# Edge and expert loop of a graph network: work of VectorE and ScalarE reordered, destination lookups with three bf16 parts side by side

### What does this kernel compute?

```python
h = (x_flat @ W_gat).reshape(M, HEADS, NUM_EXPERTS)           # 4 heads x 4 experts
a_src = (h * att_src).sum(-1)
a_dst = (h * att_dst).sum(-1)
e = jax.nn.leaky_relu(a_src[src] + a_dst[dst], negative_slope=0.2)
e_max = jax.ops.segment_max(e, dst, num_segments=M)
ee = jnp.exp(e - e_max[dst])
denom = jax.ops.segment_sum(ee, dst, num_segments=M)
alpha = ee / (denom[dst] + 1e-16)
msg = h[src] * alpha[:, :, None]
agg = jax.ops.segment_sum(msg, dst, num_segments=M)           # then layernorm, scores, top 2 gates
...
for ei in range(NUM_EXPERTS):
    hh = jax.nn.gelu(x @ W1[ei] + b1[ei], approximate=False)
    out = out + g[..., None] * (hh @ W2[ei] + b2[ei])
```

### What was edited?

VectorE adds up the step before at the start of a step, then makes the scores of the next step, and does one-hots, lookups, messages and splits for the next step in between the copies of the output tiles. ScalarE's exponential for the next step stands behind the fourth Gelu. The parts have two buffers. A destination lookup is one matmul of 24 columns a slot (three parts times eight values) in place of three accumulated ones of 8 columns, in a PSUM region that is not doubled any more, and a reduction on VectorE adds the three parts.

```diff
--- before.py
+++ after.py
@@ -1242,10 +1242,11 @@
                 ev = u("gat_ev", [P, 2 * STEP, HEADS])
                 ee = u("gat_ee", [P, 2 * STEP, HEADS])
                 msg = u("gat_msg", [P, STEP, TW])
-                parts = u("gat_parts", [P, STEP, PARTS, TW], bf16)
+                parts = u("gat_parts", [P, 2, STEP, PARTS, TW], bf16)
                 drow = u("gat_drow", [P, 2, STEP * P], bf16)
                 hot = u("gat_hot", [P, 2 * STEP, P], bf16)
                 hot_t = u("gat_hot_t", [P, 2 * STEP, P], bf16)
+                dst_now = u("gat_dst_now", [P, STEP, DW])
                 td_now = u("gat_td_now", [P, 2, PARTS, DW, STEP], bf16)
                 HN = GN // 2
                 src_sem = gathered[0:2 * STEP]
@@ -1267,7 +1268,7 @@
                     slot_sums = ps[:, 0:STEP * TW].rearrange("p (k w) -> p k w", w=TW)
                     half = lambda e: slice((e % 2) * STEP, (e % 2 + 1) * STEP)
                     tiles = lambda e: range((e % 2) * STEP, (e % 2 + 1) * STEP)
-                    dst_vals = lambda e: pd[:, (e % 2) * STEP * DW:(e % 2 + 1) * STEP * DW].rearrange("p (k w) -> p k w", w=DW)
+                    dst_parts = pd[:, 0:STEP * PARTS * DW].rearrange("p (k n) -> p k n", n=PARTS * DW)
 
                     @block.sync
                     def _(sp):
@@ -1310,23 +1311,29 @@
                         def put(e, at):
                             nc.scalar.copy(ix[:, half(e)], gat_src[:, bass.ds(at, STEP)]).then_inc(s_ix, 1)
 
+                        def weights(e, n):
+
+                            act.wait_ge(s_ev, n + 1)
+                            nc.scalar.activation(ee[:, half(e), :], ev[:, half(e), :], ACT.Exp).then_inc(s_ee, 1)
+
                         act.sem_inc(s_g, 1)
                         for e in range(2):
                             put(e, e * STEP)
+                        weights(0, 0)
 
                         def group(g, final):
                             for e in range(NE):
+                                n = g * NE + e
                                 act.wait_ge(s_y, g * (NE * GT) + (e * GT + 1))
                                 for m in range(KF):
                                     act.wait_ge(s_a, g * (NE * KF) + (e * KF + m + 1))
                                     nc.scalar.activation(hh[:, m, :].rearrange("p (n k) -> p n k", n=2), p1[:, m % 2, :, 0:HN],
                                                          ACT.Gelu, bias=b1[:, e, m:m + 1]).then_inc(s_g, 1)
-                                    if m == 0:
-                                        act.wait_ge(s_ev, g * NE + (e + 1))
-                                        nc.scalar.activation(ee[:, half(e), :], ev[:, half(e), :], ACT.Exp).then_inc(s_ee, 1)
                                     if m == 1 and not (final and e >= NE - 2):
-                                        act.wait_ge(s_msg, g * NE + (e + 1))
-                                        put(e, (g * NE + (e + 2)) * STEP)
+                                        act.wait_ge(s_msg, n + 1)
+                                        put(e, (n + 2) * STEP)
+                                if not (final and e == NE - 1):
+                                    weights(e + 1, n + 1)
 
                         with act.Fori(0, NG - 1) as g:
                             group(g, False)
@@ -1357,11 +1364,13 @@
                             dve.wait_ge(s_gd, n + 1)
                             for k in tiles(e):
                                 dve.wait_ge(src_sem[k], landed + base_of[k])
-                            V.tensor_tensor(ev[:, r, :], gs[:, r, 0:HEADS], dst_vals(e)[:, :, 0:HEADS], ALU.add)
+                            V.tensor_reduce(dst_now[:, :, :], dst_parts.rearrange("p k (q w) -> p k w q", q=PARTS), AX.X, ALU.add)
+                            dve.drain()
+                            V.tensor_tensor(ev[:, r, :], gs[:, r, 0:HEADS], dst_now[:, :, 0:HEADS], ALU.add)
                             dve.drain()
                             V.scalar_tensor_tensor(ev[:, r, :], ev[:, r, :], 0.2, ev[:, r, :], ALU.mult, ALU.max)
                             dve.drain()
-                            V.tensor_tensor(ev[:, r, :], ev[:, r, :], dst_vals(e)[:, :, HEADS:DW], ALU.subtract).then_inc(s_ev, 1)
+                            V.tensor_tensor(ev[:, r, :], ev[:, r, :], dst_now[:, :, HEADS:DW], ALU.subtract).then_inc(s_ev, 1)
 
                         def add_up(n, count):
 
@@ -1376,46 +1385,59 @@
                                     last = V.tensor_tensor(to, to, slot_sums[:, k, :], ALU.add)
                             last.then_inc(s_add, 1)
 
+                        def messages(e, n):
+
+                            r = half(e)
+                            dve.wait_ge(s_ee, n + 1)
+                            V.tensor_tensor(
+                                msg[:, :, 0:HK].rearrange("p t (h k) -> p t h k", k=NE),
+                                gs[:, r, HEADS:TW].rearrange("p t (h k) -> p t h k", k=NE),
+                                ee[:, r, :].unsqueeze(3).to_broadcast([P, STEP, HEADS, NE]), ALU.mult).then_inc(s_msg, 1)
+                            V.tensor_copy(msg[:, :, HK:TW], ee[:, r, :])
+                            dve.drain()
+
+                        def split(e, q):
+
+                            V.tensor_copy(parts[:, e % 2, :, q, :], msg[:, :, :]).then_inc(s_mv, 1)
+                            dve.drain()
+                            if q + 1 < PARTS:
+                                V.tensor_tensor(msg[:, :, :], msg[:, :, :], parts[:, e % 2, :, q, :], ALU.subtract)
+                                dve.drain()
+
                         for e in range(2):
                             lookups(e, e, 16)
                         one_hots(0, 0)
                         scores(0, 0, 16)
+                        messages(0, 0)
+                        for q in range(PARTS):
+                            split(0, q)
 
                         def group(g, final, first=False):
                             for e in range(NE):
-                                r = half(e)
                                 n = g * NE + e
-                                last_step = final and e == NE - 1
-                                dve.wait_ge(s_ee, g * NE + (e + 1))
-                                V.tensor_tensor(
-                                    msg[:, :, 0:HK].rearrange("p t (h k) -> p t h k", k=NE),
-                                    gs[:, r, HEADS:TW].rearrange("p t (h k) -> p t h k", k=NE),
-                                    ee[:, r, :].unsqueeze(3).to_broadcast([P, STEP, HEADS, NE]), ALU.mult).then_inc(s_msg, 1)
-                                V.tensor_copy(msg[:, :, HK:TW], ee[:, r, :])
-                                dve.drain()
-                                dve.wait_ge(s_mm, g * NE + (e + 1))
-                                for q in range(PARTS):
-                                    V.tensor_copy(parts[:, :, q, :], msg[:, :, :]).then_inc(s_mv, 1)
-                                    dve.drain()
-                                    if q + 1 < PARTS:
-                                        V.tensor_tensor(msg[:, :, :], msg[:, :, :], parts[:, :, q, :], ALU.subtract)
-                                        dve.drain()
+                                more, ahead = not (final and e == NE - 1), not (final and e >= NE - 2)
                                 if first and e == 0:
                                     dve.sem_inc(s_add, 1)
                                 else:
-                                    add_up(g * NE + (e - 1), g * NE + (e + 1))
-                                if not last_step:
-                                    one_hots(e + 1, g * NE + (e + 1))
-                                if not (final and e >= NE - 2):
-                                    dve.wait_ge(s_gd, g * NE + (e + 1))
-                                    lookups(e, g * NE + (e + 2), g * 32 + 16 * (e // 2 + 2))
-                                dve.wait_ge(s_free, g * NE + (e + 1))
+                                    add_up(n - 1, n + 1)
+                                if more:
+                                    scores(e + 1, n + 1, g * 32 + 16 * ((e + 1) // 2 + 1))
+                                dve.wait_ge(s_free, n + 1)
                                 for k in range(GT):
                                     dve.wait_ge(s_y, g * (NE * GT) + (e * GT + k + 2))
                                     V.tensor_tensor(yo[:, e % 2, k * D:(k + 1) * D], p2[:, (e * GT + k) % 2, 0:D], b2[:, e, :],
                                                     ALU.add).then_inc(s_ye, 1)
-                                if not last_step:
-                                    scores(e + 1, g * NE + (e + 1), g * 32 + 16 * ((e + 1) // 2 + 1))
+                                    if k == 0 and more:
+                                        one_hots(e + 1, n + 1)
+                                    if k == 1 and ahead:
```

(17 more changed lines are left out.)

### What did one profiled run look like?

One profiled execution on the slowest core, in us unless ns is written; L12 is line 12 of the kernel. 1 busy time (PEld: TensorE's weight loads), 2 busy tenths in 40 slices (PEclk: granted clock), 3 DMA queues, 4 the chain that ended last, 5 costly groups with the idle time before them and its releaser, 6 DMA issues. The chain is left out here.

```text
span 2294.2 us, 30357 instructions
## 1 busy us (share of the span) xinstructions
PE 1718.3 (75%) x6936; PEld 1076.9 (47%) x6936; DVE 1158.1 (50%) x3350; ACT 790.8 (34%) x2190; POOL 1142.1 (50%) x1141
## 2 busy tenths in 40 slices
PE   0557777777798748888888881379999889955998
PEld 0345444444444626666666660243343333323776
DVE  7766555555543433333333337755555555565434
ACT  0089988888243722222222223220000000003231
POOL 1577777777500047555555512247777777750000
PEclk9799999999999559988888885665555665556999
DMA  4233333333300211111111115033333333321000
GB/s 138 63 106 105 105 104 104 105 105 104 83 2 0 84 33 47 45 47 53 52 45 45 45 26 240 30 97 105 105 105 104 105 105 105 105 60 46 12 23 22
DMA packets 89571, 172.92 MB, mean 75 GB/s; under 512 B 29879, under 2 KB 53032, under 8 KB 89512
## 3 DMA queue, kind: packets, MB, share of 16 engines
q0 software_dynamic: 49280, 113.04, 18.6%
q1 hardware_dynamic: 40232, 59.23, 7.5%
HBM read 148.59 MB, written 23.60 MB: 75 GB/s over the span
## 5 line engine op out<-in xcount | busy, mean ns | idle before, releaser
L774 POOL DMA_INDIRECT mp_rows<-rows_table,mp_idx x840 | 808.8, 963 | 326.7 <-issue 278.9
L823 PE MATMUL mp_ps<-mp_rows,mp_hot 128*128 128x257 f32 x1680 | 739.9, 544 | 213.6 <-DMA mp_rows<-rows_table,mp_idx 157.0
L823 PEld LDWEIGHTS mp_ps<-mp_rows,mp_hot 128*128 128x128 f32 x1680 | 338.6, 243 | 604.1 <-DMA mp_rows<-rows_table,mp_idx 400.5
L807 DVE TENSOR_TENSOR acc<-acc,mp_ps 128x257 f32 x840 | 355.4, 423 | 348.0 <-PE mp_ps L823 194.2
L1304 POOL DMA_INDIRECT gat_gs<-gat_src_table,gat_ix x280 | 291.9, 1043 | 233.5 <-ACT gat_ix L1311 152.0
L793 DVE TENSOR_SCALAR mp_hot<-iota,mp_drel 128x128 f32<-128x128 f32 x864 | 212.4, 307 | 125.0 <-issue 118.6
L1480 PE MATMUL ex_ps<-ex_w,ex_hh 128*128 128x256 f32 x800 | 242.0, 455 | 13.2 <-ACT ex_hh L1322 13.2
L749 ACT COPY mp_drel<-slot_dst 128x3 f32 (+1 forms) x280 | 52.1, 186 | 535.4 <-PE mp_ps L823 454.0
L1466 PE MATMUL ex_ps<-acc,H 128*128 (+1 forms) x640 | 194.6, 449 | 0.3 <-ACT ex_hh L1322 0.3
L1480 PEld LDWEIGHTS ex_ps<-ex_w,ex_hh 128*128 128x128 f32 x800 | 172.9, 228 | 40.9 <-issue 12.1
L1322 ACT ACTIVATE ex_hh<-ex_ps,ex_b 128x640 f32<-128x640 f32 x80 | 63.4, 793 | 353.7 <-PE ex_ps L1466 353.5
(11 more groups left out here) (375 smaller groups left out, 1682.2 us busy)
## 6 DMA issues: line engine op xcount, KB each, us to landing
mp_rows<-rows_table,mp_idx POOLq DMA_INDIRECT x840, 2.7
expert_outputs<-ex_yo SPq DMA_DIRECT2D x20, 640.0 KB, 3.0
gat_yst<-expert_outputs SPq DMA_DIRECT2D x4, 2560.0 KB, 23.6
gat_drow<-gat_dst_rows SPq DMA_DIRECT2D x20, 448.0 KB, 3.6
gat_gs<-gat_src_table,gat_ix POOLq DMA_INDIRECT x280, 2.4
rows_table<-H SPq DMA_DIRECT2D x5, 640.0 KB, 3.9
rows_table<-lin_out SPq DMA_DIRECT2D x5, 640.0 KB, 3.3
X<-in_x SPq DMA_DIRECT2D x1, 3072.0 KB
```

Source lines behind the costliest of these rows:

```text
L774: pool.indirect_dma_start(out=rows[:, k, 0:D], out_offset=None, in_=rows_d, in_offset=bass.IndirectOffsetOnAxis(ap=idx[:, k:k + 1], axis=0 ...
L807: last = nc.vector.tensor_tensor(to, to, ps[:, (u % 2) * UNIT + k, 0:RW], ALU.add)
L823: last = nc.tensor.matmul(ps[:, (u % 2) * UNIT + k, 0:RW], hot[:, u * UNIT + k, :], rows[:, u * UNIT + k, :], start=True, stop=True)
```

### How long did it take before?

| | before |
|---|---|
| time, median of 3 runs | 2298.08 us (2295.53 to 2299.83) |
| profiled execution | 2295.99 us, span 2294.2 us |
| TensorE (PE) busy | 1718.3 us, 75% |
| VectorE (DVE) busy | 1158.1 us, 50% |
| ScalarE (ACT) busy | 790.8 us, 34% |
| GpSimd (POOL) busy | 1142.1 us, 50% |
| granted TensorE clock, whole span | 0.806 of full speed |
| stretch 820 to 1390 us, which holds the loop | PE busy 458.27 us, DVE 205.81, ACT 131.04, POOL 291.93, clock 0.87 |

### What did the forecast say?

TensorE was taken to set the pace of the edge and expert loop: 26.9 - 3.7 - 2.3 - 0.8 = 20.1 us a step, 19 x 6.8 = 129 us less about 2, 2298 - 127 = 2171 us, range 2145 to 2210.

### What happened to the run time?

Change in run time: -4.9%.

| | before | after |
|---|---|---|
| time, median | 2296.81 us (4 runs, 2294.39 to 2299.83) | 2183.31 us (4 runs, 2182.73 to 2183.98) |
| ratio | | 0.9505, 95% interval 0.9489 to 0.9522 |
| profiled span | 2294.2 us | 2182.0 us |
| first gather of the stage to the first work on `gat_agg` behind it | 827.8 to 1391.0, 563.2 us | 832.3 to 1280.3, 448.0 us |
| start of the first output tile, first to last step, over 19 | 26.6 us a step | 20.9 us a step |

The kernel is 4.95% faster, 113.5 us. The stage of the edges and experts alone is 115.2 us shorter, so the whole gain lies there. The rest of the profiled execution is 3 us longer.

What follows compares the result with a forecast made beforehand.

Steps and rivals of the forecast that it cites:

- The wait of 3.7 us a step would go.: Edge and expert loop: TensorE's wait for VectorE's additions before the slot sums, 3.7 us a step, given back.
- The clock would come back and give 2.3 us a step.: Two output blocks behind TensorE's wait: no longer slowed by the clock at half, 2.3 us a step given back.
- Fewer lookups would be worth 0.8 to 1.0 us a step.: Lookups on TensorE: 14 small matmuls instead of 42, at 38 ns each, saving 0.8 to 1.0 us a step.
- The reduction, 0.5 us, would lie off the path.: New reduction on VectorE: about 0.5 us, off the path that sets the step.
- A step would be 20.1 us, the time 2171 us.: Edge and expert loop: step from 26.9 to 20.1 us, 19 x 6.8 = 129 us saved, less about 2 us.
- 2 us for the messages and splits ahead of the loop: Ahead of the loop: messages and splits put there cost about 2 us, taken off the 129 us gain.
- VectorE's and GpSimd's work would nearly fill a step without binding it: In the 20.1 us step: VectorE about 19 us, GpSimd 17.5 to 19 us; neither binds, a little may leak back.
- The slower rivals: Loop: clock stays at half, some 2450 us; or VectorE delays TensorE 2 us a step, near 2210 us; slower 0.02.

Runs made afterwards that it cites:

- the filler: 18 matmuls of 256 columns with unread results, put on TensorE ahead of its wait for the additions in the kernel before; 2337.85 us, ratio 1.0182.

### Why was the prediction right, and what it missed?

The main cause of the 113.5 us is the place of VectorE's additions in its own order. In the kernel before they came behind exponential, messages and splits, and TensorE stood still 3.7 us a step in front of the slot sums. TensorE then ran the next output block in 3.76 us in place of 1.97, at a granted clock of 0.50, and with what followed that cost 2.55 us more. The change runs the additions under the hidden-layer blocks, and TensorE waits for them 1.0 us in twelve steps in place of 44.1. The new order with the old lookups took 2184.1 us, so it carries 111 us of the gain. With all else of the change kept and only the additions moved behind the next scores, the kernel took 2361.1 us, 178 us more than the kernel after the change, and TensorE stood 7.9 us a step in front of the slot sums.

**The wait of 3.7 us a step would go.** Right as to the result. It was incomplete as to the means: the additions alone, moved first, took the kernel only from 2295.2 to 2252.3 us. TensorE then waited 2.6 us or more for the last Gelu, up to 6.6 us, because ScalarE stood in front of its index copy, which needs the messages, and these now came later. With that copy behind the fourth Gelu it was 2222.5 us. The rest of the order, messages and parts made a step ahead and VectorE's work spread between the output copies, brings it to 2184.1 us (new order, old lookups). Against the kernel before, timed beside each, that is 43, 74 and 111 us: of the 111 us of the order 43 come with the additions first, 31 more once ScalarE does not hold its Gelus back, and 37 with the rest. That is the split in this sequence of steps; in another the shares would differ, as the parts hang together.

**The clock would come back and give 2.3 us a step.** Right, and near in the size. The granted clock of the loop was 0.87 and is 1.00, and the output block behind the wait fell from 3.76 to 1.97 us. A kernel with the old order, in which TensorE worked through the whole wait on matmuls whose result nobody reads, ran that block in 1.97 us as well, at a granted clock of 1.00. Its stretch from the slot sums to the next step was 8.3 us, where the kernel before took 10.6 to 11.1, 2.55 us more on average. TensorE was busy for 98% of the time there (209.4 of 214 us), and for 84% at a granted clock of 0.87 in the kernel before. So the clock of this stage fell because TensorE stood still, and not for the load of the stage. The forecast of 2.3 us was a little low, and so was the step from which it was taken off, 26.9 us against 27.3 in the middle of the loop; the two nearly cancel, by luck. In the kernel before the granted clock was 0.50 in the 3 us behind the wait (1075 to 1078 us) and 1.00 from 1080 to 1083 us.

**Fewer lookups would be worth 0.8 to 1.0 us a step.** This is the step that missed in size. The measured gain is 0.38 us in an ordinary step (20.91 with the old lookups, 20.53 with the new, same order). The prediction priced one matmul as 0.46 us over twelve, 38 ns, with the tail of the last one in it, and took the 14 wider ones to cost no more each. What they cost is the time from their start to the start of the hidden-layer block behind them, here in the kernel before and then in the kernel after, both at a granted clock of 1.00:

```profile
1062.26 0.46 PE L1436 MATMUL gat_gd<-gat_td_now,gat_hot_t 128*128 128x8 bf16 x12
...
1062.57 2.40 PE L1466 MATMUL ex_ps<-acc,H 128*128 x8
```

```profile
1007.51 0.35 PE L1457 MATMUL gat_gd<-gat_td_now,gat_hot_t 128*128 128x24 bf16 x4
...
1007.68 2.40 PE L1487 MATMUL ex_ps<-acc,H 128*128 x8
```

That is 0.31 us for twelve, 26 ns each, and 0.17 us for four, 42 ns each. Over the four groups of a step it comes to some 0.5 us less. Of the four, three bring 0.12, 0.14 and 0.12 us, which is the 0.38 (2.39, 2.55 and 2.48 us from hidden-layer block to hidden-layer block before, 2.27, 2.41 and 2.36 after). The gain of the last is lost: it stands in front of TensorE's wait for the last Gelu, and this wait grew from 0.66 to 0.78 us. Ahead of the loop all lookups of a step stand in one piece, kernel before and kernel after, but at a granted clock of 0.50:

```profile
832.03 1.29 PE L1436 MATMUL gat_gd<-gat_td_now,gat_hot_t 128*128 128x8 bf16 x42 [14.84 <-DVE gat_hot_t L1351]
```

```profile
836.52 0.81 PE L1457 MATMUL gat_gd<-gat_td_now,gat_hot_t 128*128 128x24 bf16 x14 [14.85 <-DVE gat_hot_t L1358]
```

There it is 31 ns each for 42 and 58 ns each for 14. Why a matmul costs 26 ns with 8 columns and 42 ns with 24, both at a granted clock of 1.00, was not tried. On the whole time the lookups show next to nothing: in the old order alone they gave 2293.0 against 2295.2 us, as TensorE only waited the longer, and in the new order the stage is 448.0 us with them and 450.6 without.

**The reduction, 0.5 us, would lie off the path.** Right in the ordinary step (0.51 us, under the first output tile).

**A step would be 20.1 us, the time 2171 us.** The time was 2183.3, 12 us more. The steps were 20.9 us on average, 15 us more over 19 steps: 8 us because an ordinary step is 20.53 us, which comes from the lookups, 5 us in the first step and 2 us in two steps at the turn of the loop. The step before, 26.6 us on average from output tile to output tile and not 26.9, takes another 5 us off the gain. Outside these 19 steps the kernel gained some 8 us more than forecast: the prediction took off 2 us for the messages and splits ahead of the loop, but the first output tile came 32.5 us after the first gather before the change and 32.2 after it, and from the last step's first output tile to the end of the stage it was 24.6 us and is 19.3. So the 12 us are what is left of larger errors on both sides. The first step is 25.74 us, 5.2 us above an ordinary one, and was not foreseen:

```profile
870.57 0.51 DVE L1367 TENSOR_REDUCE gat_dst_now<-gat_gd 128x112 f32<-128x336 f32 x1 [13.13 <-DMA gat_gs<-gat_src_table,gat_ix]
...
872.34 3.46 PE L1501 MATMUL ex_ps<-ex_w,ex_hh 128*128 128x256 f32 x8 [3.58 <-DVE ex_yo L1428]
```

The scores now stand ahead of the output copies. In the first step the gathers for them are still on the way, VectorE waits 13.1 us for the last, the output copy waits with it, and TensorE stands 3.58 us; the tile behind that takes 3.46 us, at a granted clock of 0.57 over 872.34 to 875.80 us. In the new order with the old lookups TensorE stood 2.4 us at this place, the tile behind it took 1.99 us, and the first step 23.7 us. In the old order the scores stood behind the copies and that step took 20.9 us. The two steps at the turn of the loop took 21.5 and 21.4 us, about 1 us more each. That VectorE's and GpSimd's work would nearly fill a step without binding it was right. In the 250 us from 920 to 1170 VectorE was busy for 130.5 us and idle in front of its additions, with no wait that the profile shows, for 79.4, and GpSimd was busy for 174.4 and idle in the same way in front of its gathers for 49.8. After the first step GpSimd's gathers waited for their indices (26.1 us in twelve steps), not TensorE for the gathers.

**The slower rivals** did not come true. The clock did not stay at half: it was 1.00 from 920 to 1170 us. VectorE's work in front of the output copies held TensorE up in the first step, and by 0.2 to 0.3 us at each turn of the loop (from the slot sums to the fourth output tile 0.48 and 0.44 us, where it is 0.23 in other steps).

### What carries over to other kernels?

Read a wait as a place in the order of the engine that ends it: here 8 us of additions cost nothing under the hidden blocks and 178 us for the whole kernel when they stood one item later, behind work that had to wait for the end of those blocks. Before moving one item, follow every engine whose program waits for what it pushes back; a small copy on ScalarE that waits for the messages cost some 30 us of the gain. Here waits of 3.3 to 4.5 us on TensorE cost 2.3 to 2.8 us more in clock, so price both. Price a few small matmuls by the distance to what starts behind them, not by a row with its tail, at the clock at which they will run (those with 8 columns took 26 ns each at a granted clock of 1.00 and 31 ns at 0.50, those with 24 columns 42 and 58 ns), and look whether a wait right behind them takes the gain back.

### What did the runs show of the hardware that was not expected?

VectorE stands idle for some 4 us where its loop turns, with no wait that the profile shows. In the kernel after this came twice, four steps apart (3.96 and 3.70 us), against 0.5 us at other steps in the same place:

```profile
1028.20 0.17 DVE L1385 TENSOR_TENSOR gat_sums<-gat_sums,gat_acc 128x20 f32 x1 [3.96 <-issue]
```

The code of VectorE's loop holds four steps, so the turn is the likely place; what the 4 us are was not tried. They delay the additions, and the slot sums wait 0.5 us for them in that step. With the additions first but messages and parts not made a step ahead, the same idle time was 4.8 to 4.9 us, the slot sums waited 4.4 us for their parts, and those two steps took 27.0 and 27.1 us against 22.8. With the parts made ahead they are 1 us longer than the others (21.5 and 21.4 us against 20.53), or, with the old lookups, not longer at all (20.92 us each against 20.91, with 3.90 and 3.70 us idle). The second surprise is the price of the small matmuls: four with 24 columns took 0.17 us where twelve with 8 columns took 0.31, 0.55 of the time and not a third, and in one piece ahead of the loop, at a granted clock of 0.50, 14 took 0.81 us where 42 took 1.29, 0.63 of it. The third is a matter of reading: in these traces each f32 matmul stands twice in the records. The 18 a step of the filler are 36, and the 400 of the output tiles (20 steps, five tiles, four each) are 800, so that the eight output matmuls of a block in the prediction are four.
